# Attention and feed-forward in one program without a barrier, with W's first two groups laid between the last pieces of the sum

## The edit

There is one block, and no meeting of the engines in the middle. Buffers of the attention stand on the left or on the right of SBUF, so that those of the right can be freed earlier and take the first half of the feed-forward's weights. PSUM banks are shared by name. TensorE lays the units of the first two groups between the last three pieces of the sum; DVE, ACT and GpSimd work on these groups between the last additions; the first normalisation of the feed-forward comes ahead of the last two additions. ACT and SyncE wait for the last stores of x1 only where a buffer needs it. Apart from the buffers' places, the feed-forward jobs stay as they were.

```diff
-        with ExitStack() as phase:
+        with nc.Block() as block:
+            left, early, late = ExitStack(), ExitStack(), ExitStack()
...
-                    for g in range(NG + LAG):
+                for g in range(NG):
...
+                pe.wait_ge(s_exp, 2 * NG - 2)
+                for n in range(2):
+                    unit(pe, 0, n)
+                pe.wait_ge(s_exp, 2 * NG)
+                for n in range(2, 4):
+                    unit(pe, 0, n)
+                sum_piece(NG - 3)
+                for n in range(2):
+                    unit(pe, 1, n)
+                sum_piece(NG - 2)
+                sum_piece(NG - 1)
+                for n in range(2, 4):
+                    pe.wait_ge(s_x1, NG - 3 + n)
+                    unit(pe, 1, n)
...
+            early.close()
+            wc = [sb_late("wc0", [P, NP, 2, HK, CH], F16)]
+            uc = [None, sb_late("uc1", [P, NP, 2, HK, P], F16)]
...
+            def _(sp):
+                store_x1(sp, B * NQ - 3)
+                sp.wait_ge(s_stats2, STEPS * (B - 1))
+                for q in range(NQ):
+                    sp.wait_ge(s_x1_stored[q], 16 * (B - 1))
+                load_xh(sp, 0)
+                store_x1(sp, B * NQ - 2)
+                store_x1(sp, B * NQ - 1)
...
+            def _(dve):
+                add_piece(dve, NG - 4)
+                for n in range(NG - 5, NG - 3):
+                    sum_stats(dve, n)
+                ffn_scale(dve)
+                w_quad(dve, 0)
+                add_piece(dve, NG - 3)
+                sum_stats(dve, NG - 3)
+                w_first(dve, 1)
+                normalise(dve, 0)
+                for n in range(NG - 2, NG):
+                    add_piece(dve, n)
+                    sum_stats(dve, n)
+            left.close()
+            wc.append(sb("wc1", [P, NP, 2, HK, CH], F16))
+            uc[0] = sb("uc0", [P, NP, 2, HK, P], F16)
...
                     for q in range(NQ):
-                        act.wait_ge(s_x1_stored[q], 16 * B)
+                    act.wait_ge(s_x1_stored[q], 16 * (B - 1))
...
-                            w_quad(q)
-                            if q == 0:
-                                row_aggregate()
+                        if q > 1:
+                            w_quad(dve, q)
                             if q == 1:
-                                normalise(0)
+                            w_rest(dve, q)
+                            row_aggregate()
```

More of the change, by code:

```diff
@@ new lines, in unit @@
+            def unit(pe, q, n):
+                oi, ki = ((1, 0), (0, 0), (1, 1), (0, 1))[n]
+                p, h, k = q // 8, q // HK % 2, q % HK
+                bank = banks[SETS[q % 2][n]]
+                for t in range(4):
+                    nc.tensor.matmul(bank[:, t * P:(t + 1) * P],
+                                     w_in[:, q // 2 % 2, 2 * oi + ki, t, (k % 2) * P:(k % 2 + 1) * P],
+                                     ident[:, :], is_transpose=True, start=t == 0, stop=False)
+                o0 = 1024 * oi + CH * h
+                nc.tensor.matmul(bank[:, :], a_half[:, CH * ki + P * k:CH * ki + P * (k + 1)],
+                                 bt[:, o0:o0 + CH], start=False, stop=True).then_inc(s_unit, 1)
@@ new lines, in b_low, with normalise @@
+            def b_low(dve, q, i, bank, his):
+                k, h = q % HK, q // HK % 2
+                dve.wait_ge(s_whi, NP * q + his)
+                dst = wc[h][:, i, :, k, :]
+                nc.vector.scalar_tensor_tensor(
+                    out=dst[:, 1, :], in0=banks[SETS[q % 2][bank]], scalar=fscale[:, 0:1],
+                    in1=dst[:, 0, :], op0=ALU.mult, op1=ALU.subtract).then_inc(s_wlo, 1)
+            def normalise(dve, job):
+                b = job % B
+                dve.wait_ge(s_xh_in, 16 * (job + 1))
+                dve.wait_ge(s_rstd2, b + 1)
+                for r in range(CT):
+                    rows = u32n[:, r, :, :].rearrange("p i c -> p (i c)")
+                    nc.vector.tensor_scalar(rows, rows, mv2[:, b, r, 0:1], rstd2[:, b, r:r + 1],
+                                            ALU.subtract, ALU.mult).then_inc(s_norm, 1)
@@ new lines, in _, with rstd_of, u_low, ctx_max @@
+            @block.gpsimd
+            def _(pool):
+                nc.gpsimd.memset(ident[:, :], 0.0).then_inc(s_ident0, 1)
+                nc.gpsimd.memset(minus_half[:, :], -0.5).then_inc(s_half, 1)
+                pool.wait_ge(s_ident0, 1)
+                nc.gpsimd.affine_select(out=ident[:, :], in_=ident[:, :], compare_op=ALU.not_equal, fill=1.0,
+                                        base=0, pattern=[[-1, P]], channel_multiplier=1).then_inc(s_ident, 1)
+                pool.wait_ge(s_half, 1)
+                nc.gpsimd.partition_all_reduce(cmaxa[:, :], minus_half[:, 0:1], P, RMAX).then_inc(s_first, 1)
+                def rstd_of(b):
+                    pool.wait_ge(s_vare, b + 1)
+                    nc.gpsimd.tensor_tensor(rstd[:, b % 2, :], vare[:, :], minus_half[:, 0:CT],
+                                            ALU.pow).then_inc(s_rstd, 1)
+                def u_low(b, i):
+                    q, ct = divmod(i, CT)
+                    cols = slice(q * CH, (q + 1) * CH)
+                    pool.wait_ge(s_uh, 8 * b + i + 1)
+                    nc.gpsimd.tensor_tensor(ul[:, ct, cols], u32[:, ct, :], uh[:, ct, cols],
+                                            ALU.subtract).then_inc(s_ul, 1)
+                def ctx_max(b):
+                    pool.wait_ge(s_cmax, b + 1)
+                    if b > 0:
+                        nc.gpsimd.tensor_tensor(idle_pool[:, :], minus_half[:, 0:1], minus_half[:, 1:2], ALU.add)
+                    nc.gpsimd.partition_all_reduce(cmaxa[:, :], cmax[:, :], P, RMAX).then_inc(s_cmaxa, 1)
+                pool.wait_ge(s_first, 1)
+                pool.wait_ge(s_wmax, 1)
+                nc.gpsimd.partition_all_reduce(wmaxa[:, 0:1], wmax[:, 0:1], P, RMAX).then_inc(s_wmaxa, 1)
+                ctx_max(0)
+                pool.wait_ge(s_wmax, 3)
+                nc.gpsimd.partition_all_reduce(wmaxa[:, 1:3], wmax[:, 1:3], P, RMAX).then_inc(s_wmaxa, 1)
+                rstd_of(0)
+                for i in range(4):
+                    u_low(0, i)
+                for g in range(NG):
+                    b, m = divmod(g, STEPS)
+                    to, i = ahead(g)
+                    if to is not None:
+                        u_low(to, i)
+                    if m == 0 and b + 1 < B:
+                        ctx_max(b + 1)
+                    if m == 4 and b + 1 < B:
+                        rstd_of(b + 1)
+                    if m == 5 and b > 0:
+                        pool.wait_ge(s_vare2, b)
+                        nc.gpsimd.tensor_tensor(rstd2[:, b - 1, :], vare2[:, :], minus_half[:, 0:CT],
+                                                ALU.pow).then_inc(s_rstd2, 1)
+                pool.wait_ge(s_fmax, 3)
+                nc.gpsimd.partition_all_reduce(fmaxa[:, :], fmax[:, :], P, RMAX).then_inc(s_fmaxa, 1)
@@ new lines, in _, with ctx_high, gv_high, u_make @@
+            @block.scalar
+            def _(act):
+                def ctx_high(b):
+                    act.wait_ge(s_csc, 4 * b + 4)
+                    nc.scalar.activation(ctxh[:, :, :], ctxr[:, :, :], ACT.Copy,
+                                         scale=cscale[:, 0:1]).then_inc(s_ctxh, 1)
+                def gv_high(b, k):
+                    act.wait_ge(s_gv_ps, 4 * b + k + 1)
+                    if k < 2:
+                        nc.scalar.activation(gh[:, b % 2, k, :], ps_g[k % 2][:, :], ACT.Copy,
+                                             scale=2.0 ** GV_EXP).then_inc(s_gvh, 1)
+                    else:
+                        act.wait_ge(s_com, 4 * b + 4)
+                        nc.scalar.activation(vh[:, b % 2, 2 * k - 4:2 * k - 2, :].rearrange("p t c -> p (t c)"),
+                                             ps_g[k % 2][:, :], ACT.Copy, scale=vscale[:, 0:1]).then_inc(s_gvh, 1)
+                def u_make(b, i):
+                    q, ct = divmod(i, CT)
+                    cols = slice(q * CH, (q + 1) * CH)
+                    if i == 0:
+                        act.wait_ge(s_nmr, b + 1)
+                    if 8 * b + i >= 2:
+                        act.wait_ge(s_ul, 8 * b + i - 1)
+                    nc.scalar.activation(u32[:, ct, :], x_slots[b % 3][:, ct, cols], ACT.Identity,
+                                         bias=nmr[:, b % 2, ct:ct + 1], scale=rstd[:, b % 2, ct:ct + 1]
+                                         ).then_inc(s_u32, 1)
+                    if b > 0:
+                        act.wait_ge(s_att, 8 * (b - 1) + 2 * q + 2)
+                    act.wait_ge(s_u32, 8 * b + i + 1)
+                    nc.scalar.activation(uh[:, ct, cols], u32[:, ct, :], ACT.Copy).then_inc(s_uh, 1)
+                def load_piece(n):
+                    act.dma_start(wscan[:, n % 2, :], w_pieces[n, :, :]).then_inc(s_scan_in[n % 2], 16)
+                def scan(n):
```

(171 more changed lines are left out.)

1723 lines of the change are left out of this document (736 added, 987 removed).

## The computation

```python
x = x + tanh(g_xattn) * xattn(layernorm(x), ctx)      # q,k,v, softmax over 512, skip term
x = x + tanh(g_ffn) * ffn(layernorm(x))
# xattn: skip(Wskip, u) + v @ softmax(q k / 16)
# ffn:   u2 @ W.T + bias + sum_n (u2 @ A_n.T) @ (coef_n * B_n).T   W is 2048 x 2048
```

## The kernel as it stood

| what | before |
|---|---|
| time, median of 3 runs | 2215.41 us (2213.53 to 2218.29) |
| profiled execution: time, span | 2218.36 us, 2216.5 us |
| PE busy | 2172.9 us (98%) |
| DVE busy | 1527.4 us (69%) |
| ACT busy | 902.3 us (41%) |
| POOL busy | 971.2 us (44%) |

### Profiler output for the unedited kernel

One profiled execution on the slowest core, in us unless ns is written; L12 is line 12 of the kernel. 1 busy time (PEld: TensorE's weight loads), 2 busy tenths in 40 slices (PEclk: granted clock), 3 DMA queues, 4 the chain that ended last, 5 costly groups with the idle time before them and its releaser, 6 DMA issues.

```text
span 2216.5 us, 28478 instructions
## 1 busy us (share of the span) xinstructions
PE 2172.9 (98%) x10208; PEld 1013.1 (46%) x10208; DVE 1527.4 (69%) x2705; ACT 902.3 (41%) x1589; POOL 971.2 (44%) x715
## 2 busy tenths in 40 slices
PE   5999999999999999989999999999999999999999
PEld 2444444444444444444444444444454444444444
DVE  6888888888888888876545454545575656565653
ACT  5666767677767777653111111111351111111110
POOL 2112222222122212155545454444587767677776
PEclk8999999999999999999999999999999999999999
DMA  5677778877788777757686777767748676776763
GB/s 173 156 174 178 172 183 182 182 178 175 178 179 181 179 177 172 174 155 226 182 221 170 218 174 210 186 198 195 227 149 241 167 218 172 213 185 204 190 200 100
DMA packets 625100, 409.77 MB, mean 185 GB/s; under 512 B 524864, under 2 KB 542272, under 8 KB 624832
## 3 DMA queue, kind: packets, MB, share of 16 engines
q1 hardware_dynamic: 620352, 391.18, 68.8%
q10 hardware_dynamic: 4608, 16.78, 2.9%
HBM read 181.41 MB, written 100.66 MB: 127 GB/s over the span
## 4 chain that ended last, share of the span: by engine, by line
PE 54%; DVE 1%; ACT 1%; issue 1%; DMA 0%; POOL 0%; ACTq 0%; DVEq 0%
PE ps_b L1402 5%; PE ps_c L1402 5%; PE ps_b L1401 5%; PE ps_c L1401 5%; PE ps_c L1400 5%; PE ps_b L1400 5%; PE ps_a L1400 5%; PE ps_a L1401 5%; PE ps_a L1402 5%; PE ps_d L1401 2%; PE ps_d L1402 2%; PE ps_d L1400 2%; DVE uc L1266 1%; DMA xr<-in_L_ffn_W 0%; PE ps_a L1377 0%
## 5 line engine op out<-in xcount | busy, mean ns | idle before, releaser
L1127 POOL TENSOR_TENSOR xr<-xr,run 128x512 f32<-128x512 f32 x256 | 353.9, 1393 | 313.8 <-DVE run L1321 234.2
L360 POOL TENSOR_TENSOR ul<-u,uh 128x512 f16<-128x512 f32 x128 | 158.8, 1244 | 612.3 <-ACT uh L425 506.8
L1223 ACT ACTIVATE un<-u32n 128x512 f16<-128x512 f32 x192 | 115.4, 625 | 503.0 <-DVE u32n L1305 215.8
L782 PE MATMUL ps_s<-pt,vh 128*128 128x512 f16 x1024 | 305.7, 380 | 5.4 <-issue 4.7
L1310 DVE TENSOR_TENSOR un<-u32n,un 128x512 f16<-128x512 f32 x192 | 247.2, 1305 | 38.7 <-ACT un L1223 34.0
L444 ACT ACTIVATE pf<-ps_e,nbias,e_scale 128x512 f32<-128x512 f32 x256 | 198.4, 775 | 138.6 <-DVE nbias L594 138.4
L1335 DVE SCALAR_TENSOR_TENSOR xr<-ps_b,a_ffn,xr 128x512 f32<-128x512 f32 x64 | 48.1, 751 | 281.3 <-PE ps_b L1402 264.6
L611 DVE SCALAR_TENSOR_TENSOR pn<-pf,rinv,pn 128x512 f16<-128x512 f32 x256 | 180.9, 748 | 58.8 <-ACT pn L454 54.9
L1229 ACT ACTIVATE run<-ps_a,a_ffn 128x512 f32<-128x512 f32 x64 | 43.7, 686 | 423.5 <-PE ps_a L1402 415.7
L454 ACT ACTIVATE pn<-pf,rinv 128x512 f16<-128x512 f32 x256 | 170.7, 714 | 110.4 <-DVE rinv L605 110.3
L782 PE MATMUL ps_e<-gh,uh 128*128 128x512 f16 x512 | 195.1, 381 | 9.5 <-POOL ul L360 8.6
(11 more groups left out here) (168 smaller groups left out, 4100.5 us busy)
## 6 DMA issues: line engine op xcount, KB each, us to landing
xb<-in_x SPq DMA_DIRECT2D x64, 512.0 KB, 5.5
x_scratch<-xb SPq DMA_DIRECT2D x64, 512.0 KB, 4.5
u32n<-x_scratch SPq DMA_DIRECT2D x32, 1024.0 KB, 7.2
xr<-x_scratch SPq DMA_DIRECT2D x64, 512.0 KB, 6.6
acc_scratch<-xr SPq DMA_DIRECT2D x64, 512.0 KB, 5.8
xr<-acc_scratch SPq DMA_DIRECT2D x64, 512.0 KB, 6.8
out<-xr SPq DMA_DIRECT2D x63, 512.0 KB, 4.6
wscan<-in_L_ffn_W ACTq DMA_DIRECT2D x32, 512.0 KB, 4.1
```

The lines of the kernel that those rows point to most:

```text
L360: nc.gpsimd.tensor_tensor(ul[:, ct, cols], u32[:, ct, :], uh[:, ct, cols], ALU.subtract).then_inc(s_ul, 1)
L782: ins = nc.tensor.matmul(dst, lhs, rhs, start=first and n == 0, stop=last and n == len(ops) - 1)
L1127: nc.gpsimd.tensor_tensor(o, o, run[:, h, :], ALU.add).then_inc(s_add, 1)
L1223: nc.scalar.activation(un[:, SLOT[i], 0, :], operand(i), ACT.Copy).then_inc(s_uhi, 1)
```

## Forecast, written ahead of the run

The prediction took DVE to bound the weight build: starting its groups inside the attention's tail brings the third group to about 966 instead of 972.60 us, so about 6 us are won, giving 2209.5 us, range 2204 to 2214.

## Measured

About level: a run takes 0.21% less time than it did.

The changed kernel took 2211.2 us (median of 10 runs, 2209.47 to 2213.38) against 2215.49 us of the kernel before on the same chip (10 runs, 2213.03 to 2219.67). The ratio is 0.9979, with a 95% interval of 0.9971 to 0.9987: a gain of 4.3 us by the medians, between 2.9 and 6.4 us by the interval.

A forecast was written before the change was run, and what follows sets the result against it.

The forecast's parts named there:

- What bounds the build: First weight build: DVE, filled to 19.21 and 17.90 of 20 us, sets the pace; TensorE's work isn't the limit.
- The start of the third group: On DVE in the weight build: the third group starts at about 966 us instead of 972.60.
- one and a half groups of TensorE's work ahead of the last piece: Attention's tail: groups of 5.2 us laid ahead, without the 0.79 us wait, move the last piece's end from 952.7 to about 959.7.
- about 6.2 us of DVE's work behind it: After TensorE's last piece: last addition and statistics about 1.4 us, five second-group operations about 3.5, small aggregate about 1.3.
- the build as before: From the third group on: DVE's build stays unchanged, so about 6 us arrive at the first product.
- 4.02 us of idle time at the end of the attention: DVE in the attention's tail: 4.02 us idle at the end alone, waiting for pieces, to be filled with early group work.
- The 0.79 us of TensorE's idle time: TensorE before a piece of the sum: a 0.79 us wait that the change would remove.
- the 6 us that were to arrive in the whole kernel: First product of the feed-forward: about 6 us earlier, with the jobs behind it staying the same.
- The other side: Build: ACT and GpSimd become its chain, clock falls longer, costing 5 to 10 us, total 2220; slower by over 0.2%: 0.06.

## Afterwards

### Why the prediction was nearly right

**Main cause.** The kernel is faster because DVE, which sets the build of the first weights, begins it inside the attention's tail and no longer behind a meeting of the engines. From the last row maximum of the attention to the first product of the feed-forward it took 70.60 us before and 64.75 us after, 64.72 us in a second trace. With the program joined but nothing laid between the pieces it took 67.09 us, and the whole kernel 2214.32 us. So of the boundary's gain 3.5 us come from joining and 2.3 us from the laid groups and the early normalisation together: 1.0 us from the groups, with the normalisation in its late place (66.12 us), and 1.4 us from its move. The medians split it the other way: 1.4 us from joining, 3.4 us from the rest. Which part is the larger is open; that both are needed for the whole gain of the boundary is shown.

**What bounds the build.** The prediction said that DVE does, by its busy time of 19.21 and 17.90 in 20 us, and that TensorE doesn't. That held: with two of the seven combinations made for 128 of 512 columns only in six groups, which takes about 0.4 us from each of ten DVE operations ahead of the first product, the stretch fell by 3.3 us, with no work taken from another engine. GpSimd, which was busy for 19.73 us of the 20 from 960 us in the changed kernel, kept all its work in that run, so it didn't set the pace either. It isn't pure, though: of a normalisation of 2.45 us put back, 1.37 us arrived, as DVE waits for ACT in between.

**The start of the third group.** The prediction put it at about 966 instead of 972.60 us, from one and a half groups of TensorE's work ahead of the last piece and about 6.2 us of DVE's work behind it. Both terms were nearly met. The last addition, which follows TensorE's last piece, began 23.1 us after the last row maximum in the kernel after (957.69 and 934.57 us) and 16.3 us in the kernel before, 6.8 us later where 7.0 us were predicted, and from there to the third group it took 6.65 us. In all the third group came 6.37 us earlier (29.77 against 36.14 us). From there the prediction had the build as before, and it was nearly that: 34.98 us against 34.46 us, so 0.5 us were given back. Two of DVE's operations that make low halves of the feed-forward's inputs, beside GpSimd's work, were longer by 0.2 to 0.3 us.

**How the gain is made up.** The prediction read DVE's 4.02 us of idle time at the end of the attention as waiting for pieces. The pieces cost DVE waits of 1.06, 2.09 and 2.41 us; the 4.02 us stood behind the last addition, until TensorE and ACT had made the first group's inputs behind the meeting. The 0.79 us of TensorE's idle time, which the prediction took out of its sum too, went with the laid units and not with the meeting: with the program joined alone TensorE still waited 0.73 us for a transposed tile. The prediction gave joining no price on DVE's chain, and there it was worth 3.5 us. Of these, 2.24 us are an earlier start, as TensorE's first unit came 2.2 us earlier without the meeting, and 1.28 us came because the normalisation met less of GpSimd's work. The prediction didn't see the second term: more than half of the 3.81 us of this normalisation, which it counted as busy time of DVE, was a hold-up beside GpSimd. In the changed kernel it takes 1.53 us. The term isn't firm: in a second trace of the kernel before the normalisation took 2.69 us, while the first group began 1.7 us later because the granted clock had fallen.

**The total.** The prediction was 2209.5 us, in a range of 2204 to 2214 us, and 2211.2 us were measured. The mis-sized term is the 6 us that were to arrive in the whole kernel. At the boundary 5.85 us were measured; in the medians 4.3 us in the first comparison and 4.8 us in a second, with intervals that reach to 6.4 and 7.5 us. Each of these is within its uncertainty, but the gain in the median was below that of the boundary in all six comparisons with the kernel before (two of the changed kernel, four of its variants), by 1.1 to 2.3 us. They aren't independent, as most share the same runs of the kernel before; still, this speaks for a real difference, and its cause is open. One candidate is that both traces of the kernel before are of executions 2.9 and 4.2 us above its median, so that its usual boundary may be shorter than 70.6 us; no trace of a usual execution is there to show it. Another was seen but isn't shown to belong to the change: in the first trace of the changed kernel the granted clock fell to 0.91 at the second weight build, and the rest of the span took 1211.08 us; in the second trace, with the same code, the clock stayed at 1.00 there and the rest took 1208.97 us. Of six traces with the new layout three had this longer rest, the same three that had the fall; of two of the kernel before none.

**The other side.** The prediction named a longer fall of the clock by a build that is cut more often. In the first build the clock was 0.91 for the stretch of 980 to 1000 us before and after alike, and TensorE's idle time there fell from 5.6 to 4.3 us.

### What to carry to other kernels

Where one engine is busy for 98% of the span, look for the stretches where another engine sets its pace, and start that engine's chain earlier by laying its inputs between the last work of the stage before. Measure such a change from a common event of both traces to the next common event: the end of the attention alone lay up to 2.8 us apart in traces of kernels with the same attention. Then hold the medians against it, which here gave 1.1 to 2.3 us less. Put DVE's long operations on SBUF where GpSimd is idle: their place was worth more here than some of the work that was moved.

### What the hardware showed that was not expected

The same DVE operation (128x1024 float32 in SBUF, one input) took 0.80 us alone and 3.08 us beside GpSimd. The line of the kernel before, its shortest, median and longest time in ns, and GpSimd's lines there:

```profile
L1305 DVE TENSOR_SCALAR u32n<-u32n,mv,rstd x2: 803/1942/3082, 968.9 to 971.9; 128x1024 f32<-128x1024 f32 x2
```

```profile
966.89 4.51 POOL L1088 TENSOR_TENSOR wc<-uc,wc 128x512 f16<-128x512 f32 x4
```

The same two views of the kernel after, where GpSimd's four operations ran from 945.18 to 949.89 us and it was idle at 952 us:

```profile
L439 DVE TENSOR_SCALAR u32n<-u32n,mv,rstd x2: 805/808/810, 952.0 to 952.7; 128x1024 f32<-128x1024 f32 x2
```

```profile
945.18 4.71 POOL L1192 TENSOR_TENSOR wc<-uc,wc 128x512 f16<-128x512 f32 x4 [10.86 <-ACT wc L1302]
```

The slow one began at 968.87, inside GpSimd's run of four operations of about 1.15 us each, and ended at 971.95, 0.55 us after that run (966.89 + 4.51 = 971.40). The second one, behind the run, took 0.80 us. It isn't always the first that is held. The same two views of the second trace of the kernel before:

```profile
L1305 DVE TENSOR_SCALAR u32n<-u32n,mv,rstd x2: 1123/1384/1646, 971.4 to 972.5; 128x1024 f32<-128x1024 f32 x2
```

```profile
968.60 4.96 POOL L1088 TENSOR_TENSOR wc<-uc,wc 128x512 f16<-128x512 f32 x4
```

Here the first operation went through inside GpSimd's run, in 1.12 us, and GpSimd's run took 4.96 instead of 4.51 us, its last operation 1.60 instead of 1.15. The second took 1.65 us and ended at 974.11, again 0.55 us after the run. With nothing laid between the pieces it was the same (0.97 and 1.65 us, the end 0.56 us after the run). So an operation of DVE can be held over more than one operation of GpSimd, or slip in between two of them and hold up GpSimd instead; what it costs follows from where it falls. The Trainium skill states in "SBUF — State Buffer", section "Who interferes with whom", that a DVE instruction in a two-port mode and a GpSimd instruction exclude each other for a whole instruction, and that whichever comes first holds the ports. In which mode this instruction ran no trace here tells; this case's traces agree that either side can be held up (DVE by about 2.3 us, 3.08 less 0.80, GpSimd by 0.45 us), and show more: the 2.3 us are as long as two of GpSimd's operations and not one.

The granted clock fell in the same code in some executions and not in others: 0.91 in 940 to 960 us in one of two traces of the kernel before, 0.91 in 1580 to 1600 us in one of two of the changed kernel. TensorE had stood for 1.6 to 2.0 us ahead of the place in all four, and for 2.00 us in both traces of the kernel before. The length of the idle stretch alone doesn't tell the cases apart: at the second build the clock stayed at 1.00 behind 2.20 us in the kernel with the late normalisation, and fell behind 2.02 us in the changed one. Such a fall went with 1.7 us (the start of DVE's first group, 23.46 against 21.79 us) and with 2.1 us (the rest of the span, 1211.08 against 1208.97 us), about a third to a half of what the whole change gains.
